# Node one-hot of VectorE written with a batch's eight columns innermost, from 16-bit operands

## What was changed

The node one-hot of a batch keeps its 1024 values for each partition, but they lie as (node, column) in place of (column, node). The number compared with, `d_lo`, becomes a 16-bit float, as does `pos_lo` of the lane one-hots; the ramp of node numbers is copied once, ahead of the loop, into `each8`, where each number stands eight times. So the three operands of L1267 have a contiguous innermost dimension of eight 16-bit values; before, `d_lo` was 32-bit and was repeated along the innermost dimension. TensorE reads the weights of L805 with a step of eight elements (16 bytes) in place of one. Lane and relation one-hots keep their layout.

```diff
-        d_lo, rel_win, pos_hi, pos_lo = tmp(EX), tmp(EX), tmp(EC), tmp(EX)
+        d_lo, rel_win, pos_hi, pos_lo = tmp(EX // 2, f16), tmp(EX), tmp(EC), tmp(EX // 2, f16)
...
+        each8 = (h_more[0:EP, :, :].rearrange("p r d -> p (r d)")[:, 0:SB * P // 2].bitcast(f16)
+                 .rearrange("p (n s) -> p n s", s=SB))
...
-        lane_hot, node_hot = (cells[:, k * 2 * batch:(k + 1) * 2 * batch]
-                              .rearrange("p (b s n) -> p b s n", b=2, s=SB) for k in range(2))
+        lane_hot = cells[:, 0:2 * batch].rearrange("p (b s n) -> p b s n", b=2, s=SB)
+        node_hot = (cells[:, 2 * batch:4 * batch]
+                    .rearrange("p (b n s) -> p b n s", b=2, s=SB))
...
-                    pe.matmul(cnt_ps[:, 0:R * NW], node_hot[:, b, m, :], rw_hot[:, b, m, :],
+                    pe.matmul(cnt_ps[:, 0:R * NW], node_hot[:, b, :, m], rw_hot[:, b, m, :],
                               start=False, stop=False).then_inc(s_sort_mm, 1)
...
+            done(dve.tensor_copy(each8, iota16[0:EP, 0:P].rearrange("p (n s) -> p n s", s=1)
+                                 .to_broadcast([EP, P, SB])))
+
+            def turned(v, t, n, s=SB):
+                return (v[:, bass.ds(t, s)].rearrange("p (n s) -> p n s", n=1)
+                        .to_broadcast([EP, n, s]))
...
             def node_part(b, t):
-                dve.tensor_tensor(node_hot[:, b, :, :], lanes(P), spread(d_lo, t, P),
+                dve.tensor_tensor(node_hot[:, b, :, :], each8, turned(d_lo, t, P),
                                   ALU.is_equal)
```

## The computation

```python
# L0: one graph convolution, then a layer norm
deg = segment_sum(ones, dst); d = where(deg > 0, rsqrt(maximum(deg, 1)), 0)
x = layernorm(x + segment_sum((x @ W)[src] * (d[src] * d[dst])[:, None], dst))
# L1: four relational layers on top, then a layer norm
cnt = zeros((3125, 4)).at[dst, edge_type].add(1.0)
inv_deg = 1.0 / maximum(cnt[dst, edge_type], 1.0)
for l in range(4):
    h = einsum('ni,rio->rno', X, weights[l])
    agg = segment_sum(h[edge_type, src] * inv_deg[:, None], dst)
    out = layernorm(agg + X @ roots[l] + biases[l]) * gamma[l] + beta[l]
    X = elu(out) + X
return layernorm(x + X)
```

## The kernel as it stood

| what | value |
|---|---|
| time, median of 3 runs | 4900.67 us (4900.0 to 4902.37) |
| time of the profiled execution | 4904.83 us |
| its span | 4903.1 us, 78677 instructions |
| TensorE busy (matmul) | 4431.8 us, 90% of the span |
| VectorE busy | 3604.9 us, 74% |
| GpSimd busy | 3115.5 us, 64% |
| ScalarE busy | 1371.1 us, 28% |
| L802 matmuls of the placement | x2000, 447.7 us busy, 358 ns mean |
| L573 scatters of the placement | x300, 439.7 us busy, 1466 ns mean |

### One profiled run, no edit

How to read it: one execution, slowest core, us unless ns; L and a number is a source line. 1 busy time by engine, 2 the same in 40 slices (tenths; PEclk the granted TensorE clock), 3 DMA queues, 4 the chain that set the end, 5 groups by cost and what they waited for, 6 DMA issues and landing times.

```text
span 4903.1 us, 78677 instructions
## 1 busy us (share of the span) xinstructions
PE 4431.8 (90%) x20383; PEld 3352.0 (68%) x20383; DVE 3604.9 (74%) x9782; ACT 1371.1 (28%) x3465; POOL 3115.5 (64%) x3096
## 2 busy tenths in 40 slices
PE   6688888577899999899999899999899999899997
PEld 5444444234688888688888688887688887677775
DVE  7998888689677777576766567776567676677775
ACT  1016666441465655111111111111111111011111
POOL 0028888200577776677776677776677776777775
PEclk9899999689999999899999999999999999999998
DMA  2000000652466666766667766666766666666666
GB/s 60 1 1 1 1 1 1 240 220 84 149 205 201 199 205 177 239 198 200 198 199 175 221 200 198 198 200 172 231 199 199 198 198 174 211 179 184 176 182 146
DMA packets 412021, 787.05 MB, mean 161 GB/s; under 512 B 76907, under 2 KB 168377, under 8 KB 411568
## 3 DMA queue, kind: packets, MB, share of 16 engines
q0 software_dynamic: 143040, 365.21, 29.1%
q1 hardware_dynamic: 267504, 415.79, 25.4%
q10 hardware_dynamic: 1152, 2.10, 0.1%
HBM read 666.59 MB, written 115.89 MB: 160 GB/s over the span
## 4 chain that ended last, share of the span: by engine, by line
PE 72%; DVE 13%; issue 6%; DMA 4%; POOL 2%; DVEq 2%; ACT 1%; SPq 1%; ACTq 0%; POOLq 0%
PE psum L744 33%; PE psum L767 23%; PE psum L699 7%; PE psum L802 2%; DVE arena L1222 2%; DVE arena L1284 2%; DVE arena L1271 2%; DMA msg<-h_table,g_rel 2%; PE psum L709 2%; DVE found L1357 1%; PE psum L837 1%; POOL msg L591 1%; PE psum L629 1%; DMA count_blocks<-emat 1%; DVE emat L1371 1%
## 5 line engine op out<-in xcount | busy, mean ns | idle before, releaser
L591 POOL DMA_INDIRECT msg<-h_table,g_rel x1776 | 1699.4, 957 | 621.8 <-issue 320.2
L1411 DVE TENSOR_TENSOR arena<-arena,psum 128x256 f32 x2780 | 1155.7, 416 | 781.7 <-PE psum L767 752.6
L767 PE MATMUL psum<-msg,emat 128*128 128x256 f32 x4448 | 1309.6, 386 | 91.6 <-DMA msg<-h_table,g_rel 52.8
L767 PEld LDWEIGHTS psum<-msg,emat 128*128 128x128 f32 x4448 | 844.5, 193 | 363.6 <-issue 212.7
L1390 DVE TENSOR_SCALAR emat<-iota,node,weight 128x128 f32<-128x128 f32 x2224 | 805.6, 364 | 82.1 <-issue 13.1
L744 PE MATMUL psum<-arena,emat 128*128 128x256 f32 x3200 | 830.6, 383 | 23.8 <-issue 23.8
L591 POOL DMA_INDIRECT msg<-h_table,g_src x448 | 432.5, 965 | 481.0 <-PE psum L767 374.4
L573 POOL DMA_INDIRECT placed_rows<-leaving,idx x300 | 439.7, 1466 | 423.4 <-issue 419.4
L744 PEld LDWEIGHTS psum<-arena,emat 128*128 128x128 f32 x3200 | 614.5, 192 | 113.7 <-issue 28.7
L591 POOL DMA_INDIRECT hout<-h_table,g_rel x448 | 428.2, 956 | 174.4 <-issue 86.8
L802 PE MATMUL psum<-arena,emat 125*128 125x453 f16 x2000 | 447.7, 358 | 83.7 <-DVE arena L1284 83.7
(11 more groups left out here) (248 smaller groups left out, 5379.0 us busy)
## 6 DMA issues: line engine op xcount, KB each, us to landing
emat<-count_blocks SPq DMA_DIRECT2D x496, 256.0 KB, 3.3
more_blocks<-count_blocks SPq DMA_DIRECT2D x496, 256.0 KB, 3.4
count_blocks<-emat SPq DMA_DIRECT2D x200, 256.0 KB, 2.3
h_table<-hout SPq DMA_DIRECT2D x100, 512.0 KB
msg<-h_table,g_rel POOLq DMA_INDIRECT x1776, 3.6
arena<-h_table SPq DMA_DIRECT2D x24, 512.0 KB, 7.8
msg<-h_table,g_src POOLq DMA_INDIRECT x448, 3.6
hout<-h_table,g_rel POOLq DMA_INDIRECT x448, 3.5
```

What stands on the lines that cost most here:

```text
L591: pool.indirect_dma_start(out=slots[n % RING], out_offset=None, in_=table[:, :], in_offset=bass.IndirectOffsetOnAxis(ap=rows[:, t:t + 1], ...
L767: pe.matmul(agg_ps[n % NPS], emat[:, n % BODY, :], slots[n % RING], start=True, stop=True).then_inc(s_mm, 1)
L1411: dve.tensor_tensor(a, a, agg_ps[n % NPS], ALU.add).then_inc(s_acc, 1)
```

## Timing with the edit

Faster: a run takes 0.59% less time than it did.

The changed kernel takes 4873.82 us (median of 4 runs, 4872.44 to 4875.52) against 4901.52 us of the kernel before on the same chip: ratio 0.9941, 95% interval 0.9929 to 0.9953. That is 27.7 us less, where 39 us less had been forecast. In the traces the reciprocal of the counts, one of VectorE's first instructions behind the placement loop, starts at 842.7 us in place of 873.3 us. These 30.6 us are nearly all of the 31.9 us by which the two profiled executions differ (spans of 4903.1 and 4871.2 us); behind the loop nothing was changed.

The account below looks back on a forecast made before the run. The prediction took a closed loop of VectorE and TensorE to bound each 5.29 us batch; 54 us saved by the node one-hot less 15 us for strided loads gave 39 us, hence 4862 us, range 4842 to 4903 us.

Parts of the forecast that it names:

- The limit: Placement loop of 100 batches: a closed loop of VectorE and TensorE sets the batch at 5.29 us.
- The main cause: Node one-hot on VectorE in the placement loop: from 1217 to 680 ns, 0.54 us less per batch, 54 us over 100.
- The strided loads: TensorE's weights read 16 bytes apart: about 50 ns longer per load, adding 0.15 us per batch, 15 us in all.
- The second rival: GpSimd's scatters in the placement loop don't shorten and hold it at 5.29 us: nothing gained, 4901 us; no separate chance given.
- the strongest way to a slower kernel: TensorE's tail: a load four times as long, 0.39 us, adds 0.9 us per batch, near 4937 us; no separate chance given.

## Afterwards

### Why the prediction was right, and which of its terms were not

**The limit.** The prediction had a loop of VectorE and TensorE set the batch of 5.29 us: one-hots, TensorE's last products, an idle time of VectorE. That held. Without GpSimd's scatters the kernel before still took 5.28 us per batch, so they didn't set it there. A batch took 5.29 us before and 4.99 us after, 0.30 us less in nearly each of 100 batches; the reciprocal of the counts, right behind the loop, starts 30.6 us earlier (873.3 to 842.7 us), and the kernel is 27.7 us faster (4901.52 to 4873.82 us).

**The main cause.** The kernel is faster because the node one-hot takes little more than half its time. It was forecast at 680 ns, half the slope of 1.05 ns per element plus 143 ns fixed; it took 671 ns, where it had been 1217. From start to start it gives 0.53 us per batch. Neither half of the change does it alone: with the new order and the compared numbers in 32 bits the node one-hot took 1205 ns, and the lane one-hot, which got 16-bit numbers in the old order, took 825 ns before and 825 ns after with the scatters out of the way. The Trainium skill ("VectorE: DVE Perf Modes", What auto-detection actually checks) says that a two-source operation handles two elements at a time if every tensor has 16 bits and a step of one; these numbers agree.

**The strided loads.** They were forecast 50 ns longer, and were 51 ns longer (98 to 149 ns). The 0.15 us per batch that this was to cost was mis-sized: TensorE's tail of counting products grew from 0.20 to 0.25 us, so 0.05 us per batch; two thirds of what the three loads grew by stays hidden.

**The term that was left out.** The one-hot's gain less the longer tail, 0.53 - 0.05 us, would be 48 us over 100 batches. Without GpSimd's scatters the loop did end 46.0 us earlier with the change. With them VectorE gets 0.19 us per batch less: the tile one-hot behind the lane one-hot takes 0.60 us in place of 0.45, and the lane one-hot is 0.04 us slower. Taking the scatters out brought the tile one-hot back to 0.46 us and the batch from 4.99 to 4.81 us, with strided reads and new layout still in place. So the forecast of 39 us had one cost too large (0.15 for 0.05 us) and missed one of 0.19 us; the two errors had opposite signs, so it is partly luck that the sum came as near as it did to the 27.7 us measured.

**The second rival.** The prediction had weighed that the scatters, which fill all of GpSimd's time in the loop, would hold it at 5.29 us, and set that aside since no engine on the chain waits for them. In the code there is such a wait: ScalarE overwrites the rows of a scatter only when it has landed, and TensorE waits for ScalarE; in the kernels before and after it cost nothing. The scatters did shorten with the batch, from 1460 to 1361 ns in the mean. But that no wait names an engine doesn't make it harmless: what it takes can show as a longer instruction of another engine. And they weren't far from the pace: with TensorE reading 128 adjacent weights in the changed kernel, which makes its tail shorter again and the counts wrong, the kernel took 4897.52 us. Two of three scatters then took 1.84 and 1.95 us, GpSimd fell behind, and ScalarE waited 167.1 us for scatters to land.

**Who comes first.** In the even rhythms 0.04 to 0.05 us of VectorE's idle time ahead of the batch turn which of VectorE and GpSimd is held. With 0.60 us, in the kernel before, the first scatter starts 0.05 us behind the lane one-hot, takes 1.83 us, and VectorE isn't held. With 0.64 or 0.65 us it starts within 0.02 us of it, takes 1.18 us, and the tile one-hot is held for 0.15 us. The idle time isn't all: with the new order and 32-bit numbers it was 0.66 us, but in the batches where the scatter came only 0.59 us behind the lane one-hot, after a gap of 0.91 us, the tile one-hot wasn't held. One product of zeros in TensorE's tail, and nothing else, turned it: the kernel before became 25 us slower (4902.69 to 4927.74 us, 0.24 us per batch for a product worth 0.04), and the changed kernel with adjacent weights went from 7.6 us below the kernel before on its chip (4897.52 us) to 31.0 us below it (4871.69 us). The Trainium skill ("SBUF — State Buffer", Who interferes with whom) says that VectorE and GpSimd share a pair of ports to the memory, that some fast modes of VectorE take the pair for the whole instruction, and that the one that issues first makes the other wait. That in each rhythm one of the two grew while the other kept its usual length agrees with that. No run here shows the ports themselves; why a scatter grows by 0.65 us (1.18 to 1.83) beside a tile one-hot of 0.45 us, and at which moment inside its span it needs them, stays open.

### What to carry to other kernels

A two-source comparison that repeats one operand along the innermost dimension can gain nearly half its time if the batch is laid innermost and all operands are 16-bit (here 1217 to 671 ns); check both, as here neither the new order with 32-bit numbers (1205 ns) nor 16-bit numbers in the old order (825 ns before and after, on the lane one-hot) gained. A longer weight load need not cost its own length: each was 51 ns longer, and the tail grew by 0.05 us, 0.017 us for each of its last three loads. When VectorE gets faster beside scatters of GpSimd, look at the lengths of untouched instructions and at the phase of the scatters: a gain can be held back in an instruction that the diff doesn't name. Before a small cost is called bad, try the loop with a little more of it; where two engines met in a fixed rhythm here, 0.04 us more work per batch cost 0.24 us per batch in one kernel and gave about 23 us in all back in another.

### What had not been expected of the hardware

- More work made a kernel faster: with 100 columns of zeros more per batch it took 4871.69 us, without them 4897.52 us (31.0 and 7.6 us less than the kernel before on the same chip).
- A scatter of one column of records took from 1.18 to 2.08 us once the loop had settled, by where it fell in VectorE's rhythm (2.08 us with the new order and 32-bit numbers), nearly always with 0.30 us between one and the next.
- Weights read 16 bytes apart: 149 ns for a load in place of 98 ns, 1.5 times as long. A load four times as long had been named as the strongest way to a slower kernel.
